# One core, four cross attentions: key scaling on ScalarE, rotary products on VectorE from PSUM, reciprocal broadcast by one transpose

**Profile.** The page is one execution under the profiler, slowest core; times in us unless marked ns, Lnnn a source line. Parts: engine busy times, 40 slices in busy tenths (PEclk is TensorE's granted clock), DMA queues, the critical chain, the costliest instruction groups (busy, mean ns, idle before and its releaser), DMA issues. The chain is left out here.

```text
span 1834.4 us, 28808 instructions
## 1 busy us (share of the span) xinstructions
PE 1597.5 (87%) x10069; PEld 973.7 (53%) x10200; DVE 1222.3 (67%) x2189; ACT 1037.8 (57%) x1842; POOL 1175.7 (64%) x910
## 2 busy tenths in 40 slices
PE   2787899999999988698889999999886899998758
PEld 0375566665666654344545555555433776774323
DVE  7457777877778777492477767677664586657463
ACT  1237667677676766331376667666651385667251
POOL 6536768677676666443588988898752275656361
PEclk9898999999999999999999999999998899999879
DMA  2214455364553446410244444443341165546410
GB/s 115 109 61 104 105 118 135 70 151 91 133 140 75 108 100 138 170 40 1 98 106 129 129 116 88 131 128 90 78 113 60 44 137 129 111 91 136 135 75 24
DMA packets 245615, 188.51 MB, mean 103 GB/s; under 512 B 23472, under 2 KB 237104, under 8 KB 238304
## 3 DMA queue, kind: packets, MB, share of 16 engines
q1 hardware_dynamic: 241104, 148.40, 34.7%
q10 hardware_dynamic: 4368, 38.28, 5.6%
HBM read 76.48 MB, written 1.05 MB: 42 GB/s over the span
## 5 line engine op out<-in xcount | busy, mean ns | idle before, releaser
L919 POOL TENSOR_TENSOR l1x_probs<-l1x_exp,l1x_probs 128x768 bf16<-128x768 f32 x128 | 233.2, 1831 | 85.8 <-ACT l1x_probs L682 85.8
L674 ACT ACTIVATE l1x_exp<-psum,l1x_exp_bias,l1x_q_scale 128x768 f32<-128x768 f32 x128 | 127.1, 993 | 179.2 <-DVE l1x_exp_bias L840 178.8
L31 PE MATMUL psum<-round_weights_hi,context_T_hi 128*128 128x256 bf16 (+1 forms) x640 | 177.2, 277 | 23.7 <-DVE l1x_qT_lo L789 9.1
L919 POOL TENSOR_TENSOR l2x_probs<-l2x_exp,l2x_probs 128x512 bf16<-128x512 f32 x128 | 163.0, 1279 | 37.7 <-ACT l2x_probs L682 37.5
L929 POOL TENSOR_TENSOR round_weights_lo<-round_weights,round_weights_hi 128x1024 bf16<-128x1024 f32 (+1 forms) x60 | 124.1, 2073 | 97.9 <-ACT round_weights_hi L707 97.8
L32 PE MATMUL psum<-round_weights_lo,context_T_hi 128*128 128x256 bf16 (+1 forms) x640 | 177.2, 277 | 0.0
L33 PE MATMUL psum<-round_weights_hi,context_T_lo 128*128 128x256 bf16 (+1 forms) x640 | 177.2, 277 | 0.0
L838 DVE TENSOR_REDUCE l1x_score_max<-psum 128x1 f32<-128x768 f32 x128 | 121.8, 951 | 62.6 <-PE psum L33 62.4
L674 ACT ACTIVATE l2x_exp<-l2x_exp,l2x_exp_bias 128x512 f32<-128x512 f32 x128 | 92.2, 720 | 124.8 <-DVE l2x_exp_bias L834 124.2
L919 POOL TENSOR_TENSOR l3x_probs<-l3x_exp,l3x_probs 128x768 bf16<-128x768 f32 x64 | 116.2, 1819 | 51.7 <-ACT l3x_probs L682 51.6
L862 DVE STREAM_TRANSPOSE l1x_prob_blocks<-l1x_probs 128x768 f32<-128x768 f32 x128 | 124.1, 970 | 21.8 <-POOL l1x_probs L919 21.8
(11 more groups left out here) (393 smaller groups left out, 5028.4 us busy)
## 6 DMA issues: line engine op xcount, KB each, us to landing
l1x_pT<-l1x_prob_blocks SPq DMA_DIRECT2D x512, 96.0 KB, 2.3
l2x_pT<-l2x_prob_blocks SPq DMA_DIRECT2D x512, 64.0 KB, 2.0
l3x_pT<-l3x_prob_blocks SPq DMA_DIRECT2D x256, 96.0 KB, 2.3
round_weights<-l_qkv_dram ACTq DMA_DIRECT2D x12, 1536.0 KB, 6.0
l1x_wo_raw<-l_wo_dram ACTq DMA_DIRECT2D x7, 1024.0 KB, 8.5
l2x_wo_raw<-l_wo_dram ACTq DMA_DIRECT2D x7, 1024.0 KB, 8.5
round_weights<-l_qkv_dram SPq DMA_DIRECT2D x4, 1536.0 KB, 10.5
l3f_w_raw<-l_w_dram SPq DMA_DIRECT2D x6, 1024.0 KB, 11.9
```

The costliest lines, as they stand in the source:

```text
L31: pe.matmul(out, lh, rh, start=first, stop=False)
L674: act.activation(E[:], E[:] if self.rope else c.ps[:, lo:hi], ACT.Exp, bias=self.bias[:, i:i + 1], scale=scale, accum_out=self.sums[:, i:i ...
L919: pool.tensor_tensor(low, self.E[u % 3][:], high, ALU.subtract).then_inc(self.p_lo, 1)
```

**Timings so far.**

| | us |
|---|---|
| median of 3 runs (lowest, highest) | 1836.82 (1836.57, 1841.39) |
| the profiled execution | 1836.26 |
| its span in the trace | 1834.4 |

**Reference program.**

```python
# layer 1 (32 query heads on 8 key heads, width 128; keys: context and x, 768 per batch)
def rms_norm(x, w):
    var = jnp.mean(jnp.square(x), axis=-1, keepdims=True)
    return x * jax.lax.rsqrt(var + EPS) * w
q, k = rms_norm(latents @ Wq, q_norm_w), rms_norm(kv @ Wk, k_norm_w)
out = softmax(q @ k.T / sqrt(128)) @ (kv @ Wv) @ Wo
# layer 2 (32 on 8 heads, width 128; keys: context, 512 per batch; with a mask)
def _apply_rope(x):
    return x * cos + _rotate_half(x) * sin        # _rotate_half: [-x2, x1]
out = softmax(_apply_rope(q) @ _apply_rope(k).T / sqrt(128) + mask) @ v @ wo
# layer 3 (16 on 4 heads, width 96; keys: context and x, 768), no norm, no rotation
```

**Change tried.** In layer 1 the six products that scale the key rows move from VectorE to ScalarE, as copies with the row's scale, one slot later in the loop; the norm weights, one per element of the head, go to the queries instead, which lie with that element on the partition (a scale of ScalarE's copy and of VectorE's low part), so their tiles shrink to one column, and GpSimd's key scale moves from slot 6, behind the probabilities, to slot 7, ahead of them. In layer 2 ScalarE no longer copies keys and queries; VectorE makes cosine and sine products from PSUM, and GpSimd only adds. In layers 1, 2 and 3 the reciprocals of the sums are no longer split into bf16 parts by two VectorE operations and spread by two matmuls for each head; one float32 transpose for each head spreads them. The counts of the semaphores, the tiles' declarations and the layout of the two norm weights follow this and are left out below.

```diff
@@ -538,14 +538,12 @@
 
     def pe_recip(self, pe, q):
 
-        self.wait(pe, self.recip_done, 3 * q + 3)
+        self.wait(pe, self.recip_done, q + 1)
         self.wait(pe, self.o_made, q)
         for h in range(GROUP):
             i = (4 * q + h) % self.UNITS
-            for part in range(2):
-                last = pe.matmul(self.c.bank(4, P, self.HD, at=h * P),
-                                 self.recip_parts[part][:, i:i + 1].to_broadcast([P, self.HD]), self.c.ident16[:],
-                                 start=part == 0, stop=part == 1)
+            last = pe.transpose(self.c.bank(4, P, self.HD, at=h * P),
+                                self.recip[:, i:i + 1].to_broadcast([P, self.HD]), self.c.ident[:])
         last.then_inc(self.recip_made, 1)
 
     def pe_output(self, pe, q, h, s):
@@ -609,13 +607,13 @@
             rows = slice(2 * j, 2 * j + 2)
             if j == 0:
                 self.wait(act, self.pv_done, 2 * (H - 4) + 2)
-            act.activation(self.v[H % 4][0][:, rows, :], made[:, :, HD:], ACT.Copy)
+            made_v = act.activation(self.v[H % 4][0][:, rows, :], made[:, :, HD:], ACT.Copy)
+            if self.rope:
+                made_v.then_inc(self.job_act, 1)
+                return
             if self.norm:
                 if j == 0:
                     self.wait(act, self.k_rows, H)
-                raw = self.k_raw
-            elif self.rope:
-                self.wait(act, self.k_steps, 2 * (H - 1) + j + 1)
                 raw = self.k_raw
             else:
                 if j == 0:
@@ -628,16 +626,14 @@
                 act.activation(self.key_rows[0][:], self.k_raw[:], ACT.Square).then_inc(self.k_sq, 1)
             return
         t = j - self.KVB
-        if self.rope:
-            self.wait(act, self.q_steps, 2 * (H - 1) + t + 1)
-            act.activation(self.q_raw[t][:], self.block_bank(n, GROUP * HD), ACT.Copy).then_inc(self.job_act, 1)
-            return
         self.wait(act, self.scored, 8 * (H - 1))
         made = self.block_bank(n, BANK, HD)
         high = self.qT[H % 2][0][0:HD, 2 * t:2 * t + 2, :].rearrange("p h n -> p (h n)")
         if self.norm:
             cols = slice(t * BANK, (t + 1) * BANK)
-            act.activation(high, made, ACT.Copy)
+            if H == 0 and t == 0:
+                self.wait(act, self.setup_done, 1)
+            act.activation(high, made, ACT.Copy, scale=self.norm_w[:])
             self.wait(act, self.q_steps, 2 * (H - 1) + t + 1)
             act.activation(self.q_square[t], made, ACT.Square)
             if t == 0:
@@ -645,6 +641,13 @@
             act.activation(self.q_sq_parts[0][:, cols], made, ACT.Square).then_inc(self.job_act, 1)
         else:
             act.activation(high, made, ACT.Copy, scale=float(HD) ** -0.5).then_inc(self.job_act, 1)
+
+    def act_key_rows(self, act, H):
+
+        self.wait(act, self.k_steps, 2 * H + 2)
+        for i in range(self.KB):
+            last = act.activation(self.key_rows[0][:, i, :], self.k_raw[:, i, :], ACT.Copy, scale=self.k_scale[:, i:i + 1])
+        last.then_inc(self.k_rows, 1)
 
     def turn_target(self, H, k):
 
@@ -748,9 +751,12 @@
             for k, at in enumerate(self.turn_slots):
                 for H in self.half_at(s, at):
                     self.act_turn(act, H, k)
-            for j, at in enumerate(self.block_slots):
+            for j, at in enumerate(self.block_slots[:self.KVB] if self.rope else self.block_slots):
                 for H in self.half_at(s, at):
                     self.act_block(act, H, j)
+            if self.norm:
+                for H in self.half_at(s, 8):
+                    self.act_key_rows(act, H)
             for q in self.quad_at(s, self.PV - 1):
                 self.act_recip(act, q)
             self.act_weights(act, s)
@@ -764,7 +770,12 @@
     def dve_block(self, dve, H, j):
         c, HD = self.c, self.HD
         n = self.NBLK * H + j
-        self.wait(dve, self.job_act, n + 1)
+        if not self.rope:
+            self.wait(dve, self.job_act, n + 1)
+        elif j < self.KVB:
+            self.wait(dve, self.job_act, self.KVB * H + j + 1)
+        else:
+            self.wait(dve, self.job_made, n + 1)
         if j < self.KVB:
             made = self.block_bank(n, 2 * self.KW).rearrange("p (i n) -> p i n", i=2)
             rows = slice(2 * j, 2 * j + 2)
@@ -772,38 +783,43 @@
                                      ALU.subtract)
             if self.rope:
                 self.wait(dve, self.k_rows, 2 * (H - 1) + j + 1)
-                last = dve.tensor_tensor(self.k_turn[:, rows, :], made[:, :, 0:HD], self.k_cos[:, rows, :], ALU.mult)
+                dve.tensor_tensor(self.k_turn[:, rows, :], made[:, :, 0:HD], self.k_cos[:, rows, :], ALU.mult)
+                if j == 0:
+                    self.wait(dve, self.turn_made, self.XN * (H - 2) + 1)
+                last = self.dve_half_turn(dve, self.key_rows[H % 2][:, rows, :], made[:, :, 0:HD], self.k_sin[:, rows, :])
             last.then_inc(self.job_dve, 1)
             return
         t = j - self.KVB
         if self.rope:
             made = self.block_bank(n, GROUP * HD).rearrange("p (h n) -> p h n", h=GROUP)
             self.wait(dve, self.q_rows, 2 * (H - 1) + t + 1)
-            turns = self.q_cos[:, t, :].unsqueeze(1).to_broadcast([P, GROUP, HD])
-            dve.tensor_tensor(self.q_turn[t][:].rearrange("p (h n) -> p h n", h=GROUP), made, turns, ALU.mult)\
-               .then_inc(self.job_dve, 1)
+            cos, sin = (w[:, t, :].unsqueeze(1).to_broadcast([P, GROUP, HD]) for w in (self.q_cos, self.q_sin))
+            heads = lambda v: v[:].rearrange("p (h n) -> p h n", h=GROUP)
+            dve.tensor_tensor(heads(self.q_turn[t]), made, cos, ALU.mult)
+            self.wait(dve, self.turn_made, self.XN * (H - 1) + t + 2)
+            self.dve_half_turn(dve, heads(self.query_rows[t]), made, sin).then_inc(self.job_dve, 1)
             return
         made = self.block_bank(n, BANK, HD)
         high, low = (w[0:HD, 2 * t:2 * t + 2, :].rearrange("p h n -> p (h n)") for w in self.qT[H % 2])
         if self.norm:
-            dve.tensor_tensor(low, made, high, ALU.subtract).then_inc(self.job_dve, 1)
+            dve.scalar_tensor_tensor(low, made, self.norm_w[:], high, ALU.mult, ALU.subtract).then_inc(self.job_dve, 1)
         else:
             dve.scalar_tensor_tensor(low, made, float(HD) ** -0.5, high, ALU.mult, ALU.subtract)\
                .then_inc(self.job_dve, 1)
 
+    def dve_half_turn(self, dve, out, src, sin):
+
+        n = self.HD // 2
+        for half in range(2):
+            last = dve.tensor_tensor(out[:, :, half * n:(half + 1) * n], src[:, :, (1 - half) * n:(2 - half) * n],
+                                     sin[:, :, half * n:(half + 1) * n], ALU.mult)
+        return last
+
     def dve_key_sums(self, dve, H):
 
         self.wait(dve, self.k_sq, H + 1)
         self.wait(dve, self.k_steps, 2 * H - 1)
         dve.reduce_sum(self.k_sums[:], self.key_rows[0][:], AX.X).then_inc(self.k_sum, 1)
-
-    def dve_key_rows(self, dve, H):
-
-        self.wait(dve, self.k_steps, 2 * H + 2)
-        for i in range(self.KB):
-            last = dve.scalar_tensor_tensor(self.key_rows[0][:, i, :], self.k_raw[:, i, :], self.k_scale[:, i:i + 1],
-                                            self.norm_w[:], ALU.mult, ALU.mult)
-        last.then_inc(self.k_rows, 1)
 
     def dve_turn(self, dve, H, k):
 
@@ -845,13 +861,8 @@
     def dve_recip(self, dve, q):
 
         cols = slice(4 * q % self.UNITS, 4 * q % self.UNITS + 4)
-        high, low = (w[:, cols] for w in self.recip_parts)
         self.wait(dve, self.exp_done, 4 * (q + 1))
         dve.reciprocal(self.recip[:, cols], self.sums[:, cols]).then_inc(self.recip_done, 1)
-        self.wait(dve, self.recip_done, 3 * q + 1)
-        dve.tensor_copy(high, self.recip[:, cols]).then_inc(self.recip_done, 1)
-        self.wait(dve, self.recip_done, 3 * q + 2)
-        dve.tensor_tensor(low, self.recip[:, cols], high, ALU.subtract).then_inc(self.recip_done, 1)
 
     def dve_blocks(self, dve, u):
 
@@ -896,10 +907,6 @@
             if self.norm:
                 for H in self.half_at(s, 6):
                     self.dve_key_sums(dve, H)
-                for H in self.half_at(s, 7):
-                    if H == 0:
-                        self.wait(dve, self.setup_done, 1)
-                    self.dve_key_rows(dve, H)
             for q in self.quad_at(s, self.PV + self.pv_last):
                 self.dve_output(dve, q)
             for q in self.quad_at(s, self.PV + 9):
@@ -958,53 +965,30 @@
         pool.tensor_tensor(self.q_scale[H % 2][:], self.q_mean[:], self.c.minus_half[:, 0:2 * GROUP], ALU.pow)\
             .then_inc(self.q_scaled, 1)
 
-    def pool_half_turn(self, pool, out, src, sin):
-
-        n = self.HD // 2
-        for half in range(2):
-            last = pool.tensor_tensor(out[:, :, half * n:(half + 1) * n], src[:, :, (1 - half) * n:(2 - half) * n],
```

(44 more changed lines are left out.)

**After the run.** Faster: a run takes 3.8% less time than it did.

The kernel after took 1768.53 us (median of 4 runs, 1766.18 to 1769.93) against 1836.69 us (4 runs) of the kernel before, run beside it: a ratio of 0.9623, 95% interval 0.9603 to 0.9643, or 68 us less, where 32 us less was forecast. The time is outside the stated range.

A forecast was written before the change was run, and what follows sets the result against it. TensorE was taken as the bound in the first two attentions, losing time only where its queue stands still; 17 + 3 + 11 + 1 = 32 us less gave 1805 us, range 1788 to 1823.

The forecast's parts named there:

- the term for the reciprocal: Reciprocal spread: dropping its two small VectorE operations was counted as 1 us.
- nothing on TensorE: Reciprocal spread: one transpose per head instead of two bf16 matmuls was counted as no gain in TensorE's time.
- The key rows and the waits around them: First attention: key rows moved to ScalarE let VectorE run about 5 us earlier; 17 us plus 3 us gained.
- The idle time before the key transposes: First attention: of 25.8 us that TensorE stands there, a third was left standing, giving 17 us.
- The 9.5 us that TensorE stood at the reciprocal broadcast: First attention: VectorE is late there because of its key-row products; 3 us of the 9.5 counted as gain.
- the rotary products in the second attention: Second attention: GpSimd loses both sine products, VectorE takes them; 11 us of TensorE's 19.0 us wait gained.
- The step that put TensorE's wait before the query transposes down to a busy GpSimd: Second attention: the 19.0 us wait was put down to rows from GpSimd, busy 358 of 420 us.
- The prices of what was added: Six ScalarE key-row copies at most 2.4 us; eight VectorE products at most 3.3 us per half in the second attention.
- The way to a slower kernel: Second attention: VectorE's added products delay the maxima, key rows bring the first nothing; 1854 us, slower given 0.05.

**Why the prediction was wrong.**

The direction was right and the size was not: 32 us less was forecast, 68 us less was measured (1768.5 us). The main cause of the outcome is VectorE's time in front of what TensorE waits for, and much of it is time for which VectorE's operations stood until one of GpSimd's ended: of 88.1 us for the key-row products about 56, and of 67.8 us for the casts and subtractions of the reciprocals about 41. The change removes both kinds. With the key rows alone moved to ScalarE the kernel took 1807.0 us, with the reciprocal alone changed 1805.1, with the rotary products alone 1828.2, against 1835.6. For the reciprocals a run told the standing apart from the rest, 22.2 us; for the key rows the standing is seen in the durations (333 ns at the shortest, 2216 at the longest, and 52 of the 96 ended 141 to 150 ns behind a GpSimd operation), but its share in the 28.6 us is not shown.

- The step that failed most was the term for the reciprocal, counted as 1 us for its two small VectorE operations. Changed alone, the reciprocal gave 30.5 us. The forecast named no row for them; they have mean times of up to 755 ns and a total of 67.8 us. That this is a matter of their form was shown: with a float32 reciprocal in the place of each, same size, same waits, 22.2 us of the 30.5 came. That it is not TensorE's part was shown too: the transposes alone left the time at 1834.7 us, so the forecast's "nothing on TensorE" held. In the third attention, left out of the forecast, this is 9.4 of the 9.9 us.
- The key rows and the waits around them were sized at 20 us in the first attention; alone they gave 28.6 us, and that attention became 34.1 us shorter. The mechanism held: with six equal products put back on VectorE, unread, the kernel after rose from 1768.5 to 1845.0 us. The idle time before the key transposes fell by 15.6 us, from 25.8 to 10.2, where 17 were forecast. Two things were missing. TensorE's 9.1 us before the first scores, for the low parts of the queries that VectorE makes behind the key rows, are in no term; with the key rows alone moved they were gone. The 9.5 us that TensorE stood at the reciprocal broadcast, of which 3 were counted, were partly misread: 5.1 of them lie behind the attention's last key rows, where VectorE made one cast in 1.01 us and one subtraction in 2.04; they stayed 5.1 with the key rows alone moved and fell to 2.0 with the reciprocal alone changed, and the other 4.4 fell to 3.3 with the key rows alone. And a long stand was often paid again: in the kernel before TensorE stood 3.16 us up to 367.8, ran 0.9 us at the full clock, and then 3.4 us at the lower one. The windows there, and three rows of its timeline:

```profile
361.00:367.00 6.00, 3.56 (x23) 2.07 (x22) 5.90 (x11) 1.30 (x3) 2.88 (x2) 1.00 0.00 0
367.00:373.00 6.00, 5.23 (x30) 3.56 (x31) 4.37 (x8) 6.00 (x12) 3.74 (x2) 0.72 0.62 126
373.00:379.00 6.00, 5.95 (x46) 4.00 (x45) 3.78 (x7) 4.87 (x9) 6.00 (x5) 1.00 0.57 115
```

```profile
367.77 0.63 PE L500 MATMUL psum<-identity,l1x_key_rows 128*128 128x128 f32 x4 [3.16 <-DVE x_state L876]
...
370.33 0.63 PE L31 MATMUL psum<-l1x_kT_hi,l1x_qT_hi 128*128 128x512 bf16 x1
370.76 0.63 PE L32 MATMUL psum<-l1x_kT_lo,l1x_qT_hi 128*128 128x512 bf16 x1
```

  The matmul of 128x512 that takes 0.38 us elsewhere, 0.22 from start to start, took 0.63 and 0.43, and the granted clock of that window, 0.72, mixes the levels of 2.4 and 1.2 GHz. Over the first attention the clock rose from 0.97 to 0.99 and TensorE's busy time fell by 10.9 us, which no term of the sum held. Cut in windows of 1 us, the stretches with a granted clock below 0.75 went from 8 before to 2 with the key rows alone moved and to 3 in the kernel after, and came to 12, at a clock of 0.94, when the six products put back made TensorE stand 69.6 us. Stands and low clock thus came and went together in four kernels; no run changed one without the other.
- For the rotary products in the second attention 11 us were forecast, and alone they gave 7.4. The step that put TensorE's wait before the query transposes down to a busy GpSimd was mostly wrong. With the rotary products alone moved, which took 66 us from GpSimd there and gave 26 to VectorE, that wait fell only from 20.7 to 17.5 us, while the reciprocal alone, which leaves GpSimd's work as it was, brought it to 9.7. So over half of it was VectorE's queue; what GpSimd's load is worth by itself stays open.
- The prices of what was added held as bounds: six key-row copies on ScalarE took 1.9 us per half (29.8 us in 16) where at most 2.4 were allowed, and the eight VectorE products for the sines took 2.4 us per half (23.7 and 15.2 us in 16), where the bound was 3.3. The way to a slower kernel, these products pushing the maxima back, did not come: with them alone the kernel was 7.4 us faster. They read PSUM, and none took over 415 ns.

**What to carry to other kernels.**

Where VectorE and GpSimd are both at work, price a VectorE operation by the shortest, median and longest of its own rows, not by its size: a wide spread with the end at the end of a GpSimd operation is time stood, and a cast or subtraction of 128x4 stood as long here (up to 5.71 and 2.04 us) as a product of 128x128 (2.2). Look for a form that doesn't stand, such as one with an operand in PSUM or one on ScalarE, before trimming work by the element. Removing one kind can lengthen another: with the key rows gone from VectorE, the casts and subtractions of that attention went from 13.7 to 30.0 us. And where an in-order queue feeds a busy TensorE, a microsecond of VectorE was worth a third to nearly one of the whole kernel here (28.6 for the 88 of the key rows, 30.5 for 67.5, 76 for 88), in every stage that shares the helper, and a stand of some 3 us may cost clock on top.

**What the runs showed that was not expected.**

A cast of 128x4 took 5.71 us, over four GpSimd operations without a gap, where a float32 reciprocal of 128x4 took 132 to 140 ns at all 80 places. Four float32 transposes that spread one quad's reciprocals took 0.44 us from first start to the next operation, against 0.45 us for eight bf16 matmuls, and swapping them left the kernel where it was (0.9986 to 1.0005).
